# Second attention: masks added by VectorE, output projection in three fp32r products four heads late, first rotations spread over head 0

## The chip, the cores and the metric

The kernel runs on the eight cores of one Trainium2 chip. Each core computes its own share of the work, and nothing is exchanged between them in the part that is changed. The time of a run is the device time of the slowest core in microseconds (us). The engines of a core are TensorE (PE, with its weight loads as PEld), VectorE (DVE), ScalarE (ACT), GpSimd (POOL) and SyncE (SP), which here only issues transfers.

## What is computed

The reference is a chain of two layers: a small attention with 16 heads of width 16, a second attention with 16 heads of width 128 followed by a mixture of experts, a state-space layer, and a second mixture of experts. The change is in the second attention:

```
q = h @ wq + bq ; k = h @ wk + bk ; v = h @ wv + bv      # 16 heads of 128
q = q * cos + rotate_half(q) * sin                       # and k alike
scores = q @ k.T / sqrt(128) ; scores = where(causal, scores, min)
out = softmax(scores) @ v                                # per head
return concat(heads) @ wo + bo
```

A core works on 512 positions, held as NT = 4 tiles of 128.

## The kernel before, in words

The second attention is one block in which every engine has its own program, written out by hand, and the engines meet only at semaphores. It runs over 16 heads (B_H) and, in each head, over four steps (NT), so 64 steps s; step i of a head handles query tile i against the keys 0 to i, so its scores are 128, 256, 384 or 512 columns wide.

A product between two activations or of an activation and a weight is done either as one f32 product or, more often, as three fp32r products: each operand is split into a high part (ScalarE copies it with rounding to fp32r, a name ending in _h) and a low part (GpSimd subtracts, a name ending in _l), and high by high, high by low and low by high are accumulated.

TensorE, per step: `scores(s)` makes three fp32r products into one of two PSUM banks `sc` and a fourth, bf16 product of the mask with the identity, which adds the causal mask (L662). Then, at i = 0 and 1, `project(h + 2, i)` makes the queries (c = 0) or keys (c = 1) of the head after next, with six 512-wide fp32r products; at i = 2 `values(...)` makes half of the values of a pair of heads with twelve 256-wide fp32r products; at i = 3 `weigh(h - 1)` multiplies the transposed probabilities by the values. `turn(s - 3)` transposes the probabilities of three steps ago. `out_project(h - 2, t)` multiplies head h - 2's output, `b_attT`, by that head's rows of `b_wo` in f32 (L689), two tiles at i = 0, one at i = 1 and one at i = 2. Its first tile waits for ScalarE's `out_head(h - 2)` (L752), which empties the bank `ob` and adds the bias at i = 0 of the same head.

VectorE, per step: it waits for the scores, takes the row maximum (L841, `b_nmax`), takes the reciprocal of the sum of the step before (L845), and makes pieces of the rotation of head h + 2 (L821: 128 partitions; L825: two halves of 64), three pieces for c = 0 and three for c = 1, spread over four steps. The rotations of heads 0 and 1 stand ahead of step 0. A `project` for a bank waits until the three pieces of its former contents are made, and `values` at i = 2 waits until all three c = 0 pieces of head h + 2 are made (semaphore `b_parts`).

ScalarE, per step: exponential with the maximum as bias (L774), normalisation (L780), copy of the transposed probabilities (L788), and the high parts of the rotated heads (L759), of the values' weights (L738) and of the projection weights (L733). GpSimd adds up the two halves of a rotation (L870), makes the low part of a rotated head (L877), of the values' weights (L889) and of the projection weights (L883). SyncE prefetches `b_wqk` and `b_wv` for one head or pair at a time and, at h = 2, all of `b_wo` in one 2 MB transfer.

## Time and profile before

| | before |
|---|---|
| median of 3 runs | 539.92 us (539.05 to 571.58) |
| profiled execution, its own time | 538.74 us |
| its span on the slowest core (core 7) | 536.7 us |
| spans of the other cores | 527.7 to 536.4 us |
| PE busy, whole span | 435.4 us (81%) |
| DVE / ACT / POOL busy | 308.6 / 314.9 / 207.7 us |

The second attention begins near 115 us and its last product is over near 329 us. In the rows a time is the start of an instruction from the span's start and its duration; in a row of several instructions the duration reaches from the first start to the last end. Matmuls overlap in the record: each has about 0.16 us of it after the next one has begun, so the cost of a product is the distance between two starts. An f32 product appears as two records.

### The profile page before, as it was taken

The page shows a single profiled execution, that of the slowest core. Times are in us where ns is not written, and L with a number is a line of the kernel's source. Part 1 is how long each engine was busy: PE and PEld are TensorE (multiplying, and loading weights), DVE is VectorE, ACT ScalarE, POOL GpSimd, SP SyncE. Part 2 cuts the span into 40 slices and gives each one's busy share as a digit, 9 for nine tenths or more (in the row PEclk, how much of TensorE's full clock was granted, in tenths as well). Part 3 has the DMA queues.
Part 4 walks back from the last instruction along what each step waited for, and adds up shares of the span by engine and source line. Part 5 has one row for each costly group of instructions (what it writes and reads, how often), then busy time and mean ns, then how long its engine had stood idle before and what let it go on. Part 6 is the DMA issues. An engine that isn't in the chain of part 4 may idle for free. (4 is left out here: it accounts for less than half of the span.)

```text
span 536.7 us, 7765 instructions; the slowest of 8 cores (527.7 to 536.7 us)
## 1 busy us (share of the span) xinstructions
PE 435.4 (81%) x2546; PEld 319.2 (59%) x2546; DVE 308.6 (57%) x729; ACT 314.9 (59%) x754; POOL 207.7 (39%) x173
## 2 busy tenths in 40 slices
PE   3999998758799999999999875797486387776696
PEld 1565656646577777777777653686333265553354
DVE  0566566457655555555555214688566888886421
ACT  1657758213677777676777660432237799997221
POOL 1000000308856655654665201034100879896000
PEclk9989889978899999999999899589588589999599
DMA  7600000026101121010100000400395000000000
GB/s 211 184 2 2 1 2 1 1 56 220 40 22 39 27 73 39 21 59 21 40 1 1 1 1 0 158 0 1 96 296 216 0 1 1 2 2 0 0 1 10
DMA packets 16027, 24.81 MB, mean 46 GB/s; under 512 B 4431, under 2 KB 8531, under 8 KB 15732
## 3 DMA queue, kind: packets, MB, share of 16 engines
q1 hardware_dynamic: 15988, 24.32, 14.6%
q8 instruction: 21, 0.34, 0.3%
q14 instruction: 18, 0.15, 0.1%
HBM read 24.18 MB, written 0.13 MB: 45 GB/s over the span
## 5 line engine op out<-in xcount | busy, mean ns | idle before, releaser
L841 DVE TENSOR_REDUCE b_nmax<-psum 128x1 f32<-128x128 f32 (+1 forms) x64 | 31.4, 491 | 65.9 <-PE psum L662 65.8
L877 POOL TENSOR_TENSOR b_qk_l<-b_qk,b_qk_h 128x512 fp32r<-128x512 f32 x32 | 41.2, 1290 | 54.5 <-ACT b_qk_h L759 54.5
L774 ACT ACTIVATE b_pr<-psum,b_nmax 128x128 f32<-128x128 f32 (+1 forms) x64 | 33.8, 528 | 40.0 <-DVE b_nmax L841 40.0
L1307 PEld LDWEIGHTS psum<-c_diag,c_duT 128*128 128x128 f32 x256 | 32.7, 205 | 30.5 <-ACT c_diag L1389 24.3
L1307 PE MATMUL psum<-c_diag,c_duT 128*128 128x128 f32 x256 | 35.5, 295 | 18.5 <-ACT c_diag L1389 13.1
L825 DVE SCALAR_TENSOR_TENSOR b_part<-psum,b_bqk,b_rope 64x512 f32<-64x512 f32 x64 | 48.0, 750 | 2.1
L870 POOL TENSOR_TENSOR b_qk<-b_part 128x512 f32<-128x512 f32 x32 | 40.9, 1281 | 9.3 <-DVE b_part L825 9.3
L1563 POOL TENSOR_TENSOR c_dbu<-c_du,c_bs 128x512 f32<-128x512 f32 x32 | 40.3, 1279 | 7.2 <-ACT c_bs L1381 6.2
L689 PE MATMUL psum<-b_wo,b_attT 128*128 128x256 f32 x128 | 36.5, 393 | 6.3 <-ACT b_attT L752 6.3
L558 POOL TENSOR_TENSOR b_wqk_l<-b_wqk,b_wqk_h 128x512 fp32r<-128x512 f32 x2 | 2.5, 1261 | 96.5 <-ACT b_wqk_h L469 96.5
L518 DVE TENSOR_REDUCE a_nmax<-psum 128x2 f32<-128x256 f32 (+3 forms) x32 | 26.3, 821 | 21.5 <-PE psum L345 21.0
L821 DVE SCALAR_TENSOR_TENSOR b_part<-psum,b_bqk,b_rope 128x512 f32<-128x512 f32 x32 | 23.8, 742 | 25.0 <-PE psum L629 24.9
L458 ACT ACTIVATE a_pr<-psum,a_nmax 128x128 f32<-128x128 f32 (+3 forms) x64 | 33.2, 524 | 5.9 <-DVE a_nmax L518 5.4
L780 ACT ACTIVATE b_pr<-b_pr,b_rsum 128x128 f32<-128x128 f32 (+1 forms) x64 | 35.4, 553 | 0.0
L627 PE MATMUL psum<-xh,b_wqk_h 128*128 128x512 f32 x64 | 29.9, 467 | 5.8 <-POOL b_wqk_l L883 5.8
L659 PE MATMUL psum<-b_qk_h 128*128 128x128 f32 (+1 forms) x64 | 30.0, 469 | 1.9 <-POOL b_qk_l L877 1.4
L670 PE MATMUL psum<-ident,b_pr 128*128 128x128 f32 x160 | 28.6, 277 | 2.2 <-ACT scratch L788 1.5
L354 PE MATMUL psum<-ident,a_pr 128*128 128x128 f32 x160 | 26.3, 299 | 4.6 <-DVE a_prT L525 4.5
L759 ACT ACTIVATE b_qk_h<-b_qk 128x512 fp32r<-128x512 f32 x32 | 20.0, 626 | 12.3 <-POOL b_qk L870 12.3
L689 PEld LDWEIGHTS psum<-b_wo,b_attT 128*128 128x128 f32 x128 | 21.1, 192 | 9.5 <-ACT b_attT L752 8.4
L629 PE MATMUL psum<-xl,b_wqk_h 128*128 128x512 f32 x64 | 26.6, 415 | 0.0
L628 PE MATMUL psum<-xh,b_wqk_l 128*128 128x512 f32 x64 | 26.5, 414 | 0.0
(268 smaller groups left out, 1228.7 us busy)
## 6 DMA issues: line engine op xcount, KB each, us to landing
b_wqk<-in_b_wqk SPq DMA_DIRECT2D x16, 256.0 KB, 2.7
d_up<-in_d_wup SPq DMA_DIRECT2D x8, 512.0 KB, 11.5
b_wv<-in_b_wv SPq DMA_DIRECT2D x8, 256.0 KB, 2.6
b_wo<-in_b_wo SPq DMA_DIRECT2D x1, 2048.0 KB, 11.2
d_dn<-in_d_wdn SPq DMA_DIRECT2D x8, 256.0 KB, 11.4
a_wqkv<-in_a_wqkv SPq DMA_DIRECT2D x4, 384.0 KB, 5.7
b_rope<-in_b_rope SPq DMA_DIRECT2D x1, 1024.0 KB, 8.6
m_up<-in_m_wup SPq DMA_DIRECT2D x4, 256.0 KB, 3.6
```

Of the source, the lines that this page charges most:

```text
L458: act.activation(pr[s % 6][:, 0:w], sc_of(u, n)[:, 0:w], ACT.Exp, bias=nmax[:, s:s + 1], scale=1.0, accum_out=ssum[:, s:s + 1]).then_inc(s ...
L627: pe.matmul(x[:, :], wh, xh[:, kt, :], start=(kt == 0), stop=False)
L659: pe.matmul(sc[s % 2][:, 0:w], q_h[:, i * P:w], k_h[:, 0:w], start=True, stop=False)
L689: pe.matmul(total(t), attT[h % 3][:, t * P:(t + 1) * P], wo[:, h, :], start=False, stop=(h == B_H - 1 and t % 2 == 1)).then_inc(sem("b_opr ...
L774: act.activation(pr[s % (LAG + 1)][:, 0:w], sc[s % 2][:, 0:w], ACT.Exp, bias=nmax[:, s:s + 1], scale=1.0, accum_out=ssum[:, s:s + 1]).then ...
L780: act.activation(p, p, ACT.Copy, scale=rsum[:, s - 1:s]).then_inc(sem("b_pr"), 1)
L825: ins = v.scalar_tensor_tensor(out=t[lo:lo + half_p, 1, :], in0=xb[c][hi:hi + half_p, :], scalar=bqk[lo:lo + half_p, c, 1, h:h + 1], in1=r ...
L841: v.tensor_reduce(nmax[:, s:s + 1], sc[s % 2][:, 0:w], AX.X, ALU.max, negate=True).then_inc(sem("b_max"), 1)
L870: pool.tensor_tensor(qk[c][:, :], part[c][:, 0, :], part[c][:, 1, :], ALU.add).then_inc(sem("b_qk"), 1)
L877: pool.tensor_tensor(qk_l[h % 2][c][:, :], qk[c][:, :], qk_h[h % 2][c][:, :].bitcast(F32), ALU.subtract).then_inc(sem("b_qk_lo"), 1)
L1307: ins = pe.matmul(TURNED[r % 3][:, j * P:(j + 1) * P], duT[k][:, j * P:(j + 1) * P], diag[n % 2][:, j, :], start=True, stop=True)
L1563: pool.tensor_tensor(dbu[r % 4][:, :], du[:, m, :], bs[n % 2][:, :], ALU.mult).then_inc(sem("c_dbu"), 1)
```

## The change

In the second attention:

- The mask product leaves TensorE. VectorE adds the mask to the last 128 columns of the scores in PSUM, waits for its own write and then takes the maximum.
- The output of a head is kept as a high part (`att_h`, ScalarE, in place of `attT`) and a low part (`att_l`, VectorE, `out_low`, one 512-wide instruction reading `ob`). `b_wo` comes in eight transfers of 256 KB, one per pair of heads, each waited for by SyncE on the split of the pair before, and is split by ScalarE and GpSimd (`split_wo`, once per two heads). `out_project` makes three fp32r products per tile in place of one f32 product, and does so for head h - 4 instead of h - 2.
- The rotations of head 1 move from ahead of step 0 into steps 0 to 2, and those of heads 2 and 3 follow in steps 3 to 7. On TensorE `project(2, 0)` and `project(2, 1)` move from steps 0 and 1 to steps 2 and 3; on ScalarE `split_head(1, .)` moves the same way.
- Elsewhere two sets of load semaphores are merged into one each (`a_w`, `d_weights`), with the same transfers ahead of the same consumers.

```diff
-                        pe.matmul(sc[s % 2][:, 0:w], q_l[:, i * P:w], k_h[:, 0:w], start=False, stop=False)
-                        pe.matmul(sc[s % 2][:, i * P:w], ident_bf[:, :], mask_bf[:, :],
+                        pe.matmul(sc[s % 2][:, 0:w], q_l[:, i * P:w], k_h[:, 0:w],
                                   start=False, stop=True).then_inc(sem("b_scores"), 1)
...
                         if h:
-                            pe.wait_ge(sem("b_out"), h)
+                            pe.wait_ge(sem("b_out_lo"), h)
...
-                        if t == 0 and h == 0:
-                            pe.wait_ge(sem("b_wo"), 16)
-                        pe.matmul(total(t), attT[h % 3][:, t * P:(t + 1) * P], wo[:, h, :],
-                                  start=False, stop=(h == B_H - 1 and t % 2 == 1)).then_inc(sem("b_oproj"), 1)
+                            pe.wait_ge(sem("b_out_lo"), h + 1)
+                            pe.wait_ge(sem("b_wo_lo"), h // 2 + 1)
...
+                        pe.matmul(total(t), x_h, w_h, start=False, stop=False)
+                        pe.matmul(total(t), x_h, w_l, start=False, stop=False)
+                        pe.matmul(total(t), x_l, w_h, start=False,
+                                  stop=(h == B_H - 1 and t % 2 == 1)).then_inc(sem("b_oproj"), 1)
...
                         scores(s)
-                        if i < 2 and h + 2 < B_H:
+                        if h == 0:
+                            if i >= 2:
+                                project(2, i - 2)
+                        elif i < 2 and h + 2 < B_H:
                             project(h + 2, i)
...
-                        if h >= 2 and i < 3:
+                        if h >= 4 and i < 3:
                             for t in ((0, 1), (2,), (3,))[i]:
-                                out_project(h - 2, t)
-                    turn(B_STEPS - 3)
-                    turn(B_STEPS - 2)
-                    for t in range(NT):
-                        out_project(B_H - 2, t)
-                    turn(B_STEPS - 1)
+                                out_project(h - 4, t)
+                    for n in range(LAG):
+                        turn(B_STEPS - LAG + n)
+                        for t in range(NT):
+                            out_project(B_H - 4 + n, t)
...
+                    def split_wo(p):
+                        act.wait_ge(sem("b_wo"), 16 * (p + 1))
+                        if p >= 2:
+                            act.wait_ge(sem("b_oproj"), NT * 2 * (p - 1))
+                        act.activation(wo_h[p % 2][:, :, :], wo[:, :, :], ACT.Copy).then_inc(sem("b_wo_hi"), 1)
...
+                        if i == 3 and h % 2 == 1 and h < B_H:
+                            split_wo(h // 2)
...
+                    FIRST = [(h, c, piece) for h in (1, 2, 3) for c in range(2) for piece in range(3)]
+
+                    def rotations(h, i):
+                        if h < 2:
+                            s = NT * h + i
+                            n = (0, 2, 4, 6, 8, 11, 14, 17, 18)
+                            return FIRST[n[s]:n[s + 1]]
+                        return [(h + 2, c, piece) for c, piece in ROTATE[i]] if h + 2 < B_H else []
+
+                    def out_low(h):
+                        v.wait_ge(sem("b_out"), h + 1)
+                        if h >= 3:
+                            v.wait_ge(sem("b_oproj"), NT * (h - 2))
+                        v.scalar_tensor_tensor(out=att_l[h % 3][:, :], in0=ob[:, :], scalar=bv[:, h:h + 1],
+                                               in1=att_h[h % 3][:, :].bitcast(F32), op0=ALU.add,
+                                               op1=ALU.subtract).then_inc(sem("b_out_lo"), 1)
...
                             v.wait_ge(sem("b_scores"), s + 1)
+                            last = sc[s % 2][:, w - P:w]
+                            own.mark(v.tensor_tensor(last, last, mask_bf[:, :], ALU.add))
+                            own.sync()
                             v.tensor_reduce(nmax[:, s:s + 1], sc[s % 2][:, 0:w], AX.X, ALU.max,
...
+                            for head, c, piece in rotations(h, i):
+                                rotate(head, c, (piece,))
+                            if i == 0 and h >= 2:
+                                out_low(h - 2)
```

GpSimd's program stays in its order, with `split_wo` added at the end of each odd head.

What VectorE meets at the start of the attention, before: head 1's rotations (after head 0's), then steps 0 and 1 with pieces of head 2.

```order
L821 SCALAR_TENSOR_TENSOR b_part0<-psum,b_bqk,b_rope 128x512 [waits b_qk,b_proj]
L825 SCALAR_TENSOR_TENSOR b_part0<-psum,b_bqk,b_rope 64x512 x2
L821 SCALAR_TENSOR_TENSOR b_part1<-psum,b_bqk,b_rope 128x512 [waits b_qk,b_proj]
L825 SCALAR_TENSOR_TENSOR b_part1<-psum,b_bqk,b_rope 64x512 x2
L841 TENSOR_REDUCE b_nmax<-psum 128x1 [waits b_scores]
L821 SCALAR_TENSOR_TENSOR b_part0<-psum,b_bqk,b_rope 128x512 [waits b_qk,b_proj]
L841 TENSOR_REDUCE b_nmax<-psum 128x1 [waits b_scores]
L845 RECIPROCAL b_rsum<-b_ssum 128x1 [waits b_exp]
```

The same place now: steps 0, 1 and 2, and the pieces are head 1's.

```order
L879 TENSOR_TENSOR psum<-psum,mask_bf 128x128 [waits b_scores]
L881 TENSOR_REDUCE b_nmax<-psum 128x1 [waits v_own]
L843 SCALAR_TENSOR_TENSOR b_part0<-psum,b_bqk,b_rope 128x512 [waits b_qk,b_proj]
L847 SCALAR_TENSOR_TENSOR b_part0<-psum,b_bqk,b_rope 64x512
L879 TENSOR_TENSOR psum<-psum,mask_bf 128x128 [waits b_scores]
L881 TENSOR_REDUCE b_nmax<-psum 128x1 [waits v_own]
L885 RECIPROCAL b_rsum<-b_ssum 128x1 [waits b_exp]
L847 SCALAR_TENSOR_TENSOR b_part0<-psum,b_bqk,b_rope 64x512
L843 SCALAR_TENSOR_TENSOR b_part1<-psum,b_bqk,b_rope 128x512 [waits b_qk,b_proj]
L879 TENSOR_TENSOR psum<-psum,mask_bf 128x128 [waits b_scores]
L881 TENSOR_REDUCE b_nmax<-psum 128x1 [waits v_own]
L885 RECIPROCAL b_rsum<-b_ssum 128x1 [waits b_exp]
```

The maximum of step 0 moved ahead of head 1's six pieces, and the last of them now stand behind the wait for the scores of step 2.

VectorE in the first two steps of head 2, now (before, the masks and the row with `b_att_l0` are not there and the rest is in the same order):

```order
L879 TENSOR_TENSOR psum<-psum,mask_bf 128x128 [waits b_scores]
L881 TENSOR_REDUCE b_nmax<-psum 128x1 [waits v_own]
L885 RECIPROCAL b_rsum<-b_ssum 128x1 [waits b_exp]
L843 SCALAR_TENSOR_TENSOR b_part0<-psum,b_bqk,b_rope 128x512 [waits b_qk,b_proj]
L867 SCALAR_TENSOR_TENSOR b_att_l0<-psum,b_bv,b_att_h0 128x512 [waits b_out]
L879 TENSOR_TENSOR psum<-psum,mask_bf 128x128 [waits b_scores]
L881 TENSOR_REDUCE b_nmax<-psum 128x1 [waits v_own]
L885 RECIPROCAL b_rsum<-b_ssum 128x1 [waits b_exp]
L847 SCALAR_TENSOR_TENSOR b_part0<-psum,b_bqk,b_rope 64x512 x2
```

The row with `b_att_l0` is `out_low`: it waits for ScalarE's `out_head` and stands ahead of the two halves (L847) that `values` waits for.

SyncE's transfers, now, from the second pair's weights on; before, the row with `b_wo` is not there:

```order
L607 DMA b_wqk0<-in_b_wqk 128x512 [waits b_wqk_lo]
L610 DMA b_wv<-in_b_wv 128x512 [waits b_wv_lo]
L619 DMA b_wo<-in_b_wo 128x2x256 [waits b_wo_lo]
L607 DMA b_wqk1<-in_b_wqk 128x512 [waits b_wqk_lo]
L607 DMA b_wqk0<-in_b_wqk 128x512 [waits b_wqk_lo]
```

The next head's projection weights are now queued behind the wait for the split of `b_wo`.

## Rows read from the trace of the kernel before

**Rows 1.** Stretch; busy us (count) of PE, PEld, DVE, ACT, POOL; clock; transfers.
```profile
120.00:150.00 30.00, 24.69 (x123) 19.58 (x122) 21.16 (x38) 16.24 (x40) 24.04 (x21) 0.89 0.38 122
...
180.00:210.00 30.00, 29.20 (x168) 23.35 (x167) 17.57 (x36) 21.98 (x53) 17.06 (x14) 1.00 0.11 36
```

**Rows 2.** Timeline of VectorE: the maximum of step 0, heads 2 and 14.
```profile
150.67 0.29 DVE L841 TENSOR_REDUCE b_nmax<-psum 128x1 f32<-128x128 f32 x1 [1.26 <-PE psum L662]
...
296.87 0.29 DVE L841 TENSOR_REDUCE b_nmax<-psum 128x1 f32<-128x128 f32 x1 [1.14 <-PE psum L662]
```

**Rows 3.** Timeline of TensorE in head 6 (start, duration, idle before and releaser).
```profile
201.43 1.13 PE L689 MATMUL psum<-b_wo,b_attT 128*128 128x256 f32 x4 [0.40 <-ACT b_attT L752]
...
202.75 0.23 PE L662 MATMUL psum<-mask_bf,ident_bf 128*128 128x128 bf16 x1
202.79 0.48 PE L627 MATMUL psum<-xh,b_wqk_h 128*128 128x512 f32 x1
203.11 0.39 PE L628 MATMUL psum<-xh,b_wqk_l 128*128 128x512 f32 x1
203.34 0.39 PE L629 MATMUL psum<-xl,b_wqk_h 128*128 128x512 f32 x1
...
206.26 0.28 PE L646 MATMUL psum<-b_wv_h,xl 128*128 128x256 f32 x1
206.38 0.28 PE L644 MATMUL psum<-b_wv_h,xh 128*128 128x256 f32 x1
```

**Rows 4.** Timeline of VectorE and ScalarE in head 6.
```profile
199.41 0.29 DVE L841 TENSOR_REDUCE b_nmax<-psum 128x1 f32<-128x128 f32 x1 [1.14 <-PE psum L662]
...
199.73 0.37 ACT L774 ACTIVATE b_pr<-psum,b_nmax 128x128 f32<-128x128 f32 x1 [0.40 <-DVE b_nmax L841]
...
200.70 0.68 ACT L752 ACTIVATE b_attT<-psum,b_bv 128x512 f32<-128x512 f32 x1
...
203.02 0.42 DVE L841 TENSOR_REDUCE b_nmax<-psum 128x1 f32<-128x256 f32 x1 [1.42 <-PE psum L662]
...
203.54 1.53 DVE L825 SCALAR_TENSOR_TENSOR b_part<-psum,b_bqk,b_rope 64x512 f32<-64x512 f32 x2
```

**Rows 5.** Groups by line and form: busy, mean ns, idle before and releaser.
```profile
L825 DVE SCALAR_TENSOR_TENSOR b_part<-psum,b_bqk,b_rope 64x512 f32<-64x512 f32 x64 | 48.0, 750 | 2.1
...
L542 DVE TENSOR_TENSOR pre<-psum,res 128x256 f32<-128x256 f32 x4 | 1.7, 425 | 3.7 <-PE psum L403 3.7
```

**Rows 6.** Timelines of GpSimd and TensorE at the change from head 6 to 7.
```profile
210.61 1.28 POOL L883 TENSOR_TENSOR b_wqk_l<-b_wqk,b_wqk_h 128x512 fp32r<-128x512 f32 x1
...
211.94 0.50 PE L627 MATMUL psum<-xh,b_wqk_h 128*128 128x512 f32 x1 [0.40 <-POOL b_wqk_l L883]
212.27 0.39 PE L628 MATMUL psum<-xh,b_wqk_l 128*128 128x512 f32 x1
```

**Rows 7.** Timelines of TensorE, then GpSimd, at the start of the attention.
```profile
127.18 0.33 PE L659 MATMUL psum<-b_qk_h 128*128 128x128 f32 x1 [1.40 <-POOL b_qk_l L877]
...
138.93 0.50 PE L627 MATMUL psum<-xh,b_wqk_h 128*128 128x512 f32 x1 [2.80 <-POOL b_wqk_l L883]
...
139.93 0.63 PE L627 MATMUL psum<-xh,b_wqk_h 128*128 128x512 f32 x1
140.36 0.63 PE L628 MATMUL psum<-xh,b_wqk_l 128*128 128x512 f32 x1
...
150.29 0.27 PE L661 MATMUL psum<-b_qk_h,b_qk_l 128*128 128x128 f32 x1
...
140.08 2.79 POOL L915 TENSOR_TENSOR pre<-res,b_bo 128x256 f32<-128x256 f32 x4
```

**Rows 8.** Transfers by line: engine, count, size, median us from issue to landing.
```profile
b_wqk<-in_b_wqk SPq DMA_DIRECT2D x16, 256.0 KB, 2.7
```

**Rows 9.** Timelines of TensorE and VectorE in head 14 and at the end.
```profile
298.89 1.13 PE L689 MATMUL psum<-b_wo,b_attT 128*128 128x256 f32 x4 [1.55 <-ACT b_attT L752]
...
328.66 0.42 DVE L854 TENSOR_TENSOR pre<-psum,pre 128x256 f32<-128x256 f32 x1 [10.43 <-PE psum L689]
```

More of the change, by code:

```diff
@@ L375, in _ @@
                     keys(0)
-                    for g in range(1, A_GROUPS):
-                        pe.wait_ge(sem(f"a_w{g}"), 16)
+                    pe.wait_ge(sem("a_w"), 16 * (A_GROUPS - 1))
                     values(0)
@@ L571, in build_program @@
         with lay:
-            wo = sb("b_wo", [P, B_H, D], ctx=lay)
+            wo = sb("b_wo", [P, 2, D], ctx=lay)
+            wo_h, wo_l = ([sb(f"b_wo_{n}{i}", [P, 2, D], F32R, ctx=lay) for i in range(2)] for n in "hl")
             part = [sb(f"b_part{c}", [P, 2, S], ctx=lay) for c in range(2)]
@@ L579, in build_program @@
             prT = [sb("b_prT", [P, NT, S], ctx=lay)[:, :, :], scratch[:, :].rearrange("p (j s) -> p j s", j=NT)]
-            attT = [sb(f"b_attT{i}", [P, S], ctx=lay) for i in range(3)]
+            att_h, att_l = ([sb(f"b_att_{n}{i}", [P, S], F32R, ctx=lay) for i in range(3)] for n in "hl")
             none_bf = sb("b_none", [P, P], BF16, ctx=lay)
@@ L585, in build_program, with wo_pair @@
             sc, tp, ob, xb, acc = bank[0:2], bank[2], bank[3], bank[4:6], bank[6:8]
+            def wo_pair(p):
+                return a["b_wo"][2 * p * P:2 * (p + 1) * P, :].rearrange("(h p) n -> p h n", p=P)
             def total(t):
@@ L846, in _ @@
                         if h < B_H:
-                            for c, piece in ROTATE[i]:
-                                if h + 2 < B_H:
-                                    rotate(h + 2, c, (piece,))
+                            for head, c, piece in rotations(h, i):
+                                rotate(head, c, (piece,))
+                            if i == 0 and h >= 2:
+                                out_low(h - 2)
+                    out_low(B_H - 2)
+                    out_low(B_H - 1)
                     v.wait_ge(sem("b_hb"), NT)
@@ L884, in split_qk, with split_wo @@
                                            wqk_h[h % 2][:, :, :, :].bitcast(F32), ALU.subtract).then_inc(sem("b_wqk_lo"), 1)
+                    def split_wo(p):
+                        pool.wait_ge(sem("b_wo_hi"), p + 1)
+                        if p >= 2:
+                            pool.wait_ge(sem("b_oproj"), NT * 2 * (p - 1))
+                        pool.tensor_tensor(wo_l[p % 2][:, :, :], wo[:, :, :], wo_h[p % 2][:, :, :].bitcast(F32),
+                                           ALU.subtract).then_inc(sem("b_wo_lo"), 1)
                     def split_v(i):
@@ L897, in _ @@
                     split_qk(2)
-                    for c in range(2):
-                        add_up(1, c)
                     for h in range(B_H):
+                        if h == 0:
+                            add_up(1, 0)
+                            add_up(1, 1)
                         if h + 1 < B_H:
@@ L911, in _ @@
                             add_up(h + 2, 1)
+                        if h % 2 == 1:
+                            split_wo(h // 2)
                         if h == 0:
```

32 lines of the change are left out of this document (19 added, 13 removed).

## The prediction

> **What bounds the kernel now.** I looked first at the busy time of each engine in stretches of the attention. In its middle TensorE is busy for 29.2 of 30 us and no other engine for more than 22; in its first 30 us it is busy for 24.7 [rows 1]. Then at the pace: the maximum of step 0 comes at 150.67 in head 2 and at 296.87 in head 14 [rows 2], so twelve heads take 146.2 us, 12.18 each. Then at TensorE's timeline inside a head, to see what the 12.18 us are made of. What counts is the distance between starts. A 512-wide fp32r product takes 0.23 us (203.11 to 203.34), a 256-wide one 0.115 (206.26 to 206.38, eleven such in a row), an f32 product of 256 columns is two records of 0.22, 0.43 us. The mask starts at 202.75 and the second product behind it at 203.11: 0.36, less 0.23 for the first, leaves 0.13 for a mask [rows 3]. By these spacings a head has 2.77 us of projection, 1.91 of scores, 0.50 of masks, 1.38 of values, 1.08 of transposes, 2.15 of weighing and 1.73 of output projection: 11.52 us. The other 0.66 is one stall: L689 waits for ScalarE's `b_attT`, 0.40 us of idle record [rows 3]; with the 0.16 by which records overlap and 0.10 that its first product is slower, 0.66. So TensorE is the bound, with one stall per head set by the chain maximum, exponential, normalisation, `out_head`.
>
> **What the change removes.** Per head on TensorE: four masks, 0.50; four tiles of output projection from 0.43 to 3 x 0.115 = 0.345, so 0.35; and the stall, 0.66, since a head's output is now two heads old when it is used. TensorE's own work falls to 10.68 us. If nothing else waited that would be 1.5 us per head.
>
> **What it adds to VectorE.** The mask add has no row of its own. The reduction over the same 128 columns of PSUM takes 0.29 [rows 4], and an add of PSUM and SBUF over 256 columns 0.425 [rows 5], which less 128 columns (the reductions' 0.42 less 0.29 [rows 4]) is 0.29 too. I take 0.29 and 0.04 for the wait on its own write, 0.33. Bounds: 0.23 (half of the 256-column row, and the wait free) and 0.65 (the fixed part of 0.16 paid twice more, since this one also writes PSUM). `out_low` is shaped as L825, 0.75 [rows 5].
>
> The trace's row says that 128 columns cost 0.29 us, more than half of it fixed. The Trainium skill ("VectorE: DVE Perf Modes", section on the TRN2 errata) gives a fixed 120 cycles plus one per element for a PSUM source and advises tiles of at least 512 elements; its 0.26 us is an estimate that would make the sum some 0.8 us smaller, and its advice speaks against four 128-wide adds per head.
>
> **Where that lies in a head.** Zero is the end of step 0's scores. The mask and the maximum are over at 0.65; the exponential starts 0.03 later and `out_head` 0.97 after it (199.73 to 200.70, [rows 4]), so at 1.66, ending at 2.34. `out_low` follows on VectorE, free at 3.16. TensorE has made the scores of step 1 by 2.64 (projection 1.39, transposes 0.22, two tiles 0.69, scores 0.35), so VectorE comes 0.5 us late to them. Mask 0.33, maximum 0.34, reciprocal 0.18 and the two halves, 1.53 [rows 4], end at 5.55. `values` needs those halves and TensorE has room for it at 5.06; it gets going 0.15 after its release, the distance at L883 and L627 (record 211.94, next start 212.27, less 0.23) [rows 6]. It starts at 5.70: a new stall of 0.64. Before, the halves were over at 205.07 [rows 4] and `values` began at about 205.6 (its sixth record starts at 206.26 [rows 3]), so there was cover of 0.5 us, and now it is gone. The rest of the head is 5.6 us, and the head lasts 11.3.
>
> **The head after an even one.** In even heads GpSimd splits the values' weights ahead of the projection weights. L883 ends at 211.88 and TensorE's projection starts at about 212.04, a stall of 0.40 in the record [rows 6] and 0.61 counted as above, which the wait for `b_attT` swallows (it had no idle time in that head, and heads 2 to 14 all take 12.17 to 12.19). GpSimd's time there is tied to step 2's transposes, while TensorE arrives 0.34 us earlier (two masks and the cheaper tile), so the stall is 0.93 and nothing swallows it: `out_low` waits for the first piece, which waits for that projection. VectorE's step 1 starts at 3.93, the halves end at 6.32, `values` starts at 6.47, and the head lasts 12.05. A pair takes 23.33 us against 24.36: 1.03 won in place of 3.0. Heads 4 to 13 are five pairs: -5.15 us. Heads 2 and 3 have no output projection yet, but the chain through VectorE is the same: 11.1 and 12.0, -1.25 us.
>
> `split_wo` costs ScalarE about 0.6 (as it does now for 512 columns) at step 3 of odd heads and GpSimd 1.28, as L883 [rows 6]. ScalarE is done before the next maximum, GpSimd some 1.3 us before the next head's high part comes. I cost them at nothing; without that cover each costs its own length every second head, 4 to 9 us in all. SyncE now holds the next `b_wqk` back until GpSimd's split, about 2 us into the even head; landing takes 2.7 [rows 8], with the `b_wo` pair ahead of it up to 4.5, and ScalarE needs it about 9 us into the head. Covered by 2.5 us.
>
> **The start.** Until scores(0) at 127.18 nothing moves. Before, the longest stall, 2.80, was in front of `project(3, 0)` at 138.93 [rows 7]. Now follow head 1, at 0.78 us a piece, 0.65 to 1.05 for mask and maximum and 0.18 for a reciprocal. Its pieces are made at 128.4 to 130.0, 130.9 to 132.4 and 133.4 to 135.0, between masks and maxima. `project(2, 1)` can start at 135.05. GpSimd adds head 1 up by 136.3 and makes its low parts after ScalarE's high parts, which moved to steps 2 and 3, by 139.35. So scores(4) starts at 139.45. Only then may VectorE make the last piece of head 2's c = 0, over at about 142.0. Behind it GpSimd has three instructions of 1.28 in a row (add, values' weights, L883), until 145.8; its `pre` adds, 2.79 now at 140.08 [rows 7], come behind and delay nothing that TensorE waits for. `project(3, 0)` starts there: TensorE has been idle for 5.5 us. scores(5) come behind it, and the last piece of head 2 behind those; so `project(3, 1)` waits 1.9 us more, and `values` in step 6 another 2.0, for head 3's third piece, which stands behind the maximum of step 6. scores(8) end at 159.2 where the clock stays full. In the trace the products behind the 2.80 us of idle time are 0.43 apart in place of 0.23, the lower of the two clock levels (1.2 GHz) [rows 7]; twice as long a gap should have at least that behind it: 160.8. Before, they ended at 150.57 [rows 7]. The start loses 10.2 us, 8.6 to 11.
>
> The Trainium skill ("TensorE: Matmul & The Clock Gate", section "Why this matters for your kernels") warns that a pause between bursts of products brings the lower clock back; the trace agrees at 139.9.
>
> **The end.** In head 14 the stall for `b_attT` is 1.55 us [rows 9] and part of the products run at half clock. By the same chain as above, without projections, the head lasts about 10.2 in place of 12.35: -2.15. In the last head and behind it TensorE has four heads of output projection to make instead of two, of which three fill waits; the chain gains `out_low` (0.75) and two masks, and the first tiles are 0.2 cheaper. VectorE's first addition, at 328.66 [rows 9], comes 0.6 later by that count.
>
> Sum: +10.2 - 1.25 - 5.15 - 2.15 + 0.6 = +2.25 us. On the profiled execution's 538.74 that is 541.0. It is 1.2 us under the median of the runs, so the median is as good a base; the difference lies within the range.
>
> **The rivals.**
> A. TensorE stays the bound in the middle: VectorE is in time with the halves, because the mask is cheap or the order of waits is kinder. For: it is busy for only 17.6 of 30 us [rows 1], 7.1 per head, and with 2.07 us more it has 1.5 left of 10.7. Against: the chain above is latency, not load. Without the `values` stall a pair takes 22.3 us, 2.05 less than before: another 6 us, 535. Without the stall at L883 too, 529.5.
> B. The start loses little, 3 us, because the first maximum now comes ahead of head 1's pieces and the stalls overlap. For: TensorE had over 5 us of stalls there already. Against: three dependent waits on VectorE's in-order steps. That gives 534. Both A and B: 528 or less.
> C. The mask add is dear: VectorE becomes the bound. It delays `out_head` and step 1 alike, so each 0.1 us costs 0.2 per head over twelve heads, 2.4 us, and 0.3 at the start. From 0.65 us on it decides: 550. At 0.75 VectorE works 9.2 + 1.7 us per head, past TensorE's 10.7, and the kernel is at 552. Against: nothing in the trace shows a 128-wide instruction above 0.3.
> D. SyncE's held-back `b_wqk` lands late, over 7 us after the split in place of 4.5. Seven times 1 to 2 us: 548 to 555. Against: the transfers' share is 0.11 there [rows 1].
>
> **Numbers.** A run can tell about 2% from no change, here 10.8 us. My forecast, 536 to 546, has 0.56; A 0.14, of which 0.03 under 529; B 0.13, with 0.04 under 529 together with A; C 0.10, half of it above 551; D 0.07, half above 551. That makes 0.07 faster, 0.84 within 2% and 0.09 slower. The range leaves out the outer halves: 531 to 550.
>
> **What would show it.** In the new profile: heads 4 to 13 at 11.3 and 12.05 us in turn, mean near 11.7 (11.2 means A, above 12.2 means C); L651 idle about 0.6 us before `values`, released by VectorE; no idle time before the output projection in the middle; a mask add of 0.29; at the start one idle stretch of over 5 us before `project(3, 0)`, and the first maximum of head 2 near 160.9. A pace of 10.7 us per head, or the head-2 maximum before 154, would make the prediction wrong.

## The result, and the profile after

| | before | after |
|---|---|---|
| median of 5 runs each | 539.92 us (539.05 to 571.58) | 545.95 us (543.27 to 546.41) |
| profiled execution, its own time | 538.74 us | 545.95 us |
| span of the slowest core | 536.7 us (core 7) | 544.0 us (core 5) |
| mean granted clock of that core | 0.907 | 0.886 |

The ratio after to before is 1.010 (95% interval 1.007 to 1.013): slower by 1%, which is within the 2%. Forecast were 541.0 us, 531 to 550, and no change of over 2% with a chance of 0.84. Range and chances held; the point was 5 us low. Some runs of either kernel, like the one of 571.58 us, are slower as a whole, with the cores of a die at a lower granted clock, and the ratio is formed without them.

From the profile's page of the kernel after:

```profile
span 544.0 us, 7903 instructions; the slowest of 8 cores (532.2 to 544.0 us)
...
L879 DVE TENSOR_TENSOR psum<-psum,mask_bf 128x128 f32<-128x128 f32 x64 | 19.0, 297 | 46.5 <-PE psum L668 46.2
```

Where the 7.3 us of span went, by the third scores product (L661, now L668) of chosen steps on the slowest core of each; the tail ends at VectorE's first addition to `pre`:

| stretch | before | after | change | forecast |
|---|---|---|---|---|
| ahead of scores(0) | 127.5 | 127.8 | +0.3 | 0 |
| scores(0) to scores(8) | 22.83 | 37.87 | +15.04 | +10.2 |
| heads 2 and 3 | 24.36 | 23.01 | -1.35 | -1.25 |
| heads 4 to 13 | 121.83 | 115.75 | -6.08 | -5.15 |
| head 14 | 12.35 | 9.90 | -2.45 | -2.15 |
| tail | 19.83 | 20.62 | +0.79 | +0.6 |
| rest of the kernel | 208.0 | 209.0 | +1.0 | 0 |

The last row is scatter: it is the same program in both kernels, and over the cores it runs from 204.4 to 208.3 before and from 203.7 to 209.1 after, by where low-clock stretches fall.

The start first, in TensorE's timeline of the kernel after (core 5), to be held against [rows 7]:

```profile
127.51 0.33 PE L666 MATMUL psum<-b_qk_h 128*128 128x128 f32 x1 [1.46 <-POOL b_qk_l L920]
...
131.95 0.77 PE L634 MATMUL psum<-xh,b_wqk_h 128*128 128x512 f32 x1 [1.70 <-DVE b_part L847]
...
140.58 0.47 PE L666 MATMUL psum<-b_qk_h 128*128 128x128 f32 x1 [2.73 <-POOL b_qk_l L920]
...
146.83 0.80 PE L634 MATMUL psum<-xh,b_wqk_h 128*128 128x512 f32 x1 [5.34 <-POOL b_wqk_l L926]
147.43 0.63 PE L635 MATMUL psum<-xh,b_wqk_l 128*128 128x512 f32 x1
147.85 0.63 PE L636 MATMUL psum<-xl,b_wqk_h 128*128 128x512 f32 x1
...
152.38 0.47 PE L634 MATMUL psum<-xh,b_wqk_h 128*128 128x512 f32 x1 [1.79 <-DVE b_part L847]
...
157.78 0.55 PE L651 MATMUL psum<-b_wv_h,xh 128*128 128x256 f32 x1 [1.92 <-DVE b_part L847]
158.13 0.42 PE L652 MATMUL psum<-b_wv_l,xh 128*128 128x256 f32 x1
158.35 0.42 PE L653 MATMUL psum<-b_wv_h,xl 128*128 128x256 f32 x1
...
165.66 0.28 PE L668 MATMUL psum<-b_qk_h,b_qk_l 128*128 128x128 f32 x1
```

One idle stretch of 5.34 us stands in front of `project(3, 0)`, with 1.70, 2.73, 1.79 and 1.92 at the other places. Behind the longest and the last the distances are those of the half clock: 0.42 between 512-wide products (147.43 to 147.85) and 0.22 between 256-wide ones, against 0.23 and 0.115 [rows 3]. GpSimd, in front of the longest idle stretch, has the three instructions in a row:

```profile
143.08 1.26 POOL L913 TENSOR_TENSOR b_qk<-b_part 128x512 f32<-128x512 f32 x1 [2.55 <-DVE b_part L847]
144.30 1.26 POOL L939 TENSOR_TENSOR b_wv_l<-b_wv,b_wv_h 128x512 fp32r<-128x512 f32 x1
145.52 1.26 POOL L926 TENSOR_TENSOR b_wqk_l<-b_wqk,b_wqk_h 128x512 fp32r<-128x512 f32 x1
```

Busy time by stretch (columns as in [rows 1]), after:

```profile
127.00:167.00 40.00, 25.20 (x88) 19.42 (x89) 20.69 (x44) 15.00 (x41) 21.17 (x20) 0.66 0.05 13
...
180.00:210.00 30.00, 27.97 (x166) 22.88 (x165) 22.78 (x52) 23.32 (x58) 20.24 (x16) 1.00 0.14 44
```

and the same start in the kernel before:

```profile
127.00:151.00 24.00, 19.91 (x94) 15.60 (x95) 15.85 (x32) 13.77 (x37) 20.11 (x19) 0.86 0.17 55
```

TensorE's mean granted clock over the start fell from 0.86 to 0.66. Between scores(0) and scores(8) it ran at 1.2 GHz for 6.8 us before and for 27.3 us after.

In the middle VectorE's maxima of step 0 give the pace (heads 3 to 7, after; head 2's, not shown, comes at 166.30, for 160.9 in the forecast):

```profile
177.44 0.29 DVE L881 TENSOR_REDUCE b_nmax<-psum 128x1 f32<-128x128 f32 x1
...
189.31 0.29 DVE L881 TENSOR_REDUCE b_nmax<-psum 128x1 f32<-128x128 f32 x1
...
200.54 0.29 DVE L881 TENSOR_REDUCE b_nmax<-psum 128x1 f32<-128x128 f32 x1
...
212.44 0.29 DVE L881 TENSOR_REDUCE b_nmax<-psum 128x1 f32<-128x128 f32 x1
...
223.72 0.29 DVE L881 TENSOR_REDUCE b_nmax<-psum 128x1 f32<-128x128 f32 x1
```

An even head takes 11.23 to 11.28 us, an odd one 11.87 to 11.90, where each took 12.18 [rows 2]. What TensorE waits for in them:

```profile
217.64 0.36 PE L651 MATMUL psum<-b_wv_h,xh 128*128 128x256 f32 x1 [0.25 <-DVE b_part L847]
...
224.00 0.50 PE L634 MATMUL psum<-xh,b_wqk_h 128*128 128x512 f32 x1 [0.65 <-POOL b_wqk_l L926]
```

These are the two stalls that were forecast, and there is none in front of the output projection.

### The profile page after: what moved, and what is told of

The parts are those of the page before. It is cut to its first block and busy times, and to the rows that moved or that the text cites. A ratio compares the mean times of both kernels' runs of the same rounds, so it can differ in the third digit from the quotient of the medians.

```text
span 544.0 us, 7903 instructions; the slowest of 8 cores (532.2 to 544.0 us)
## 1 busy us (share of the span) xinstructions
PE 430.5 (79%) x2546; PEld 320.1 (59%) x2546; DVE 335.2 (62%) x809; ACT 317.8 (58%) x762; POOL 218.0 (40%) x181
## 5 line engine op out<-in xcount | busy, mean ns | idle before, releaser
L1360 PEld LDWEIGHTS psum<-c_diag,c_duT 128*128 128x128 f32 x256 | 32.6, 205 | 30.5 <-ACT c_diag L1442 24.3
L913 POOL TENSOR_TENSOR b_qk<-b_part 128x512 f32<-128x512 f32 x32 | 41.1, 1285 | 23.3 <-DVE b_part L847 23.1
L1360 PE MATMUL psum<-c_diag,c_duT 128*128 128x128 f32 x256 | 35.5, 295 | 18.5 <-ACT c_diag L1442 13.2
L847 DVE SCALAR_TENSOR_TENSOR b_part<-psum,b_bqk,b_rope 64x512 f32<-64x512 f32 x64 | 48.0, 750 | 2.1
L879 DVE TENSOR_TENSOR psum<-psum,mask_bf 128x128 f32<-128x128 f32 x64 | 19.0, 297 | 46.5 <-PE psum L668 46.2
L634 PE MATMUL psum<-xh,b_wqk_h 128*128 128x512 f32 x64 | 28.6, 447 | 12.9 <-POOL b_wqk_l L926 9.4
L666 PE MATMUL psum<-b_qk_h 128*128 128x128 f32 (+1 forms) x64 | 23.1, 361 | 5.0 <-POOL b_qk_l L920 4.2
L676 PEld LDWEIGHTS psum<-ident,b_pr 128*128 128x128 f32 x160 | 20.6, 145 | 9.2 <-ACT b_pr L798 4.9
```

What stands on the lines that cost most here:

```text
L634: pe.matmul(x[:, :], wh, xh[:, kt, :], start=(kt == 0), stop=False)
L676: ins = pe.transpose(tp[:, j * P:(j + 1) * P], pr[s % (LAG + 1)][:, j * P:(j + 1) * P], ident[:, :])
L847: ins = v.scalar_tensor_tensor(out=t[lo:lo + half_p, 1, :], in0=xb[c][hi:hi + half_p, :], scalar=bqk[lo:lo + half_p, c, 1, h:h + 1], in1=r ...
L913: pool.tensor_tensor(qk[c][:, :], part[c][:, 0, :], part[c][:, 1, :], ALU.add).then_inc(sem("b_qk"), 1)
L1360: ins = pe.matmul(TURNED[r % 3][:, j * P:(j + 1) * P], duT[k][:, j * P:(j + 1) * P], diag[n % 2][:, j, :], start=True, stop=True)
```

## The experiments

They ran on three other chips. There the kernel before took 556.0, 560.3 and 557.3 us (medians). The granted clock was 0.81 wherever it was not at the half in the start of the attention (but for two cores of `e8_best`, the last experiment, which were at 1.00), and for a part of its middle, on most cores for most of it; in the first pair of profiles no core showed that level there. So the paces of heads are compared at equal granted clock, and starts, scores(0) to scores(8), with the time that a core spent at the half clock in them beside. First the same two programs there, each in one stretch of 30 us of core 4 (after, then before; columns as above):

```profile
200.00:230.00 30.00, 30.00 (x160) 25.62 (x159) 19.39 (x45) 21.48 (x54) 17.91 (x16) 0.81 0.18 54
```

```profile
200.00:230.00 30.00, 29.68 (x143) 23.41 (x142) 14.33 (x30) 19.28 (x47) 14.57 (x12) 0.81 0.10 28
```

**The kernel after again, and before again.**

> The changed kernel itself, to stand beside its variants on the same chip. About 1% over the kernel before. If TensorE's granted clock in the middle is 1.0, heads 4 to 13 take 115.8 us; if it is 0.81, as in some of the cores of the first four experiments, about 123.5. The start, scores(0) to scores(8), takes 37 to 39 us.

> The kernel before, traced on the chip of the experiments. Where the granted clock is 1.0, scores(0) to scores(8) take 22.8 us and heads 4 to 13 take 121.8; where it is 0.81 in the middle, TensorE's own work exceeds the chain for the head's output and they take 130 to 135. The ratio of two runs of one kernel is 1.00.

After: 558.3 us, 0.994 of before (0.986 to 1.002). Its start takes 36.0 to 38.6 us, heads at the full clock 11.21 to 11.29 and 11.86 to 11.94 in turn, at 0.81 12.49 and 12.71. Before: start 23.0 to 24.3, heads 12.17 to 12.19 at the full clock and 13.96 at 0.81. So start and pace are the kernels' own; at 0.81 the pair gains 2.7 us (27.91 to 25.20) in place of 1.2, which pays for the start. Four maxima of before: the first two are 13.96 apart, at 0.81, and the last two 12.18, at 1.00:

```profile
219.08 0.29 DVE L841 TENSOR_REDUCE b_nmax<-psum 128x1 f32<-128x128 f32 x1 [1.70 <-PE psum L662]
...
233.04 0.29 DVE L841 TENSOR_REDUCE b_nmax<-psum 128x1 f32<-128x128 f32 x1 [1.70 <-PE psum L662]
...
300.28 0.29 DVE L841 TENSOR_REDUCE b_nmax<-psum 128x1 f32<-128x128 f32 x1 [1.14 <-PE psum L662]
...
312.46 0.29 DVE L841 TENSOR_REDUCE b_nmax<-psum 128x1 f32<-128x128 f32 x1 [1.14 <-PE psum L662]
```

The starts of the kernel after are an experiment of their own, since the cores of one execution differ only in the clock (the rows with fillers are of `e4_fill`, below; what is not at the half clock is at 1.00 on the first chip and at 0.81 on the others):

| kernel, cores | half clock in the start | start |
|---|---|---|
| after, first chip, cores 0, 2, 4, 7 | 23.9 us | 36.6 to 36.7 us |
| after, first chip, cores 1, 3, 5, 6 | 27.3 us | 37.8 to 37.9 us |
| after again, core 2 | 13.7 us | 36.0 us |
| after again, cores 4, 5 | 20.5 us | 36.5 us |
| after again, cores 0, 1, 3, 6, 7 | 27.3 us | 38.5 us |
| with fillers, cores 0, 4 | 13.7 us | 36.4 and 36.7 us |
| with fillers, cores 1, 3, 6 | 10.2 us | 35.2 us |
| with fillers, cores 2, 5 | 6.8 us | 34.9 us |
| with fillers, core 7 | 6.8 us | 34.0 us |

The Trainium skill ("TensorE: Matmul & The Clock Gate", Part 1, "Seeing it yourself") describes a level of 13/16 on a die of which three cores run dense matmuls. These chips agree (0.81) on most cores; the first pair of profiles, with all eight cores as busy, does not (1.00 [rows 1]), nor do cores 4 and 5 of `e8_best`, which stay at 1.00 through the middle too.

**The order of the first rotations: taken out of the change, and put alone into before.** `e1_rot` is the kernel after with the rotations of heads 0 and 1 ahead of step 0 and `project(2, .)` in steps 0 and 1 again:

```diff
-                        if h == 0:
-                            if i >= 2:
-                                project(2, i - 2)
-                        elif i < 2 and h + 2 < B_H:
+                        if i < 2 and h + 2 < B_H:
                             project(h + 2, i)
...
-                    for c in range(2):
-                        rotate(0, c, range(3))
+                    for h in range(2):
+                        for c in range(2):
+                            rotate(h, c, range(3))
```

> The changed kernel with the first rotations, projections and splits back in their old places (head 1 rotated ahead of step 0, project(2, .) in steps 0 and 1); masks and projection stay changed. My theory: the 15 us that the first two heads lose are all due to that order on VectorE. From scores(0) to scores(8) then take 22 to 24 us again in place of 37.9, heads 4 to 13 keep 11.57 us each, and the kernel takes 530 to 532. Rival: the loss comes from the masks and out_low loading VectorE and from SyncE's held-back transfers; then at least half of it stays, 538 or more.

`e10_rotnew` is the kernel before with that edit reversed (the new `FIRST` and `rotations`, and nothing else of the change):

> The kernel before with only the new order of the first rotations, projections and splits; masks, output projection and transfers of b_wo as before. My theory: this order alone costs 12 to 15 us at the start and nothing elsewhere, so the kernel is 12 to 15 us slower than before (ratio 1.022 to 1.027); a stretch at half clock of over 20 us appears between scores(0) and scores(8). Rival (it needs the mask adds on VectorE too): 6 us or less.

Measured: `e1_rot` 543.3 us against 556.0 of before, start 23.5 to 25.3 us, the half clock for 3.4 to 10.2 us of it. `e10_rotnew` 566.8 against 557.3, start 35.0 to 36.0 us, 12 longer than before's 23.0 to 24.3, heads as before. The clock over the start, in `e1_rot` (core 4) and `e10_rotnew` (core 2):

```profile
132.00:156.00 24.00, 19.09 (x82) 15.02 (x82) 17.91 (x39) 13.74 (x36) 19.99 (x19) 0.77 0.09 22
```

```profile
122.00:158.00 36.00, 23.87 (x89) 18.07 (x89) 17.82 (x33) 13.80 (x35) 19.83 (x18) 0.63 0.10 28
```

In the start the order put alone costs 12 us, and taken out of the change it gives back 12 to 13 (`e3_f32`, with the start of the kernel after on the same chip, has 36.0 to 38.6). The whole time of `e10_rotnew` grew by 9.5 us and not by the 12 to 15 expected: most cores spent some 10 us less at 0.81 behind the start than before does, which by the paces of its heads is 1.5 us; the rest is not accounted for. The rest of the change, by `e1_rot`, is worth about 2.3% there.

**How much of it is the clock.** `e4_fill` is the kernel after with 28 products around scores(4) whose result nobody reads:

```diff
+                    def fill(n):
+                        for _ in range(n):
+                            pe.matmul(ob[:, :], ident_bf[:, :], ident_bf[:, :].unsqueeze(1).to_broadcast([P, NT, P]),
+                                      start=True, stop=True)
...
+                        if s == 4:
+                            fill(8)
                         scores(s)
+                        if s == 4:
+                            fill(20)
```

> The changed kernel with 8 and 20 products of 512 columns that nobody reads, ahead of and behind the scores of step 4, where TensorE has nothing to do for 2.7 and 5.3 us. Nothing else changes. My theory: 4 to 5 of the 15 us lost at the start are the lower clock level (27.3 us of half clock between scores(0) and scores(8) in place of 6.8); with TensorE busy the low stretches shrink to 14 us or less and the start gets 3 to 5 us shorter: 541 to 543. Rival (the waits alone cost it, the clock level hides in them): no difference, or slower by what the fillers stick out.

```profile
136.09 5.43 PE L692 MATMUL psum<-ident_bf 128*128 128x512 bf16 x20
...
141.61 0.55 PE L634 MATMUL psum<-xh,b_wqk_h 128*128 128x512 f32 x1
...
122.00:159.00 37.00, 29.86 (x114) 20.20 (x115) 20.70 (x44) 14.63 (x39) 20.84 (x20) 0.73 0.06 14
```

Measured: 552.7 us. The rows are of core 1: the fillers cover the 5.3 us in front of `project(3, 0)`, which starts 5.98 us after scores(4) (135.63, not shown) as against 6.25 in the kernel after. So the waits stayed, and the start takes 34.0 to 36.7 us. `e3_f32` (below), with the same start on the same chip, takes 36.0 to 38.6. On core 1 it is 35.2 against 38.6, with 10.2 us at the half clock against 27.3: 3.4 us of the loss are clock alone. The other waits still lowered it, so this is a lower bound of the clock's part. The table gives a second estimate: with fillers and 6.8 us at the half clock the start takes 34.0 to 34.9 us, before with the same 6.8 us 24.1 to 24.3 (`b_before`). Some 10 us of the 15 are thus the waits, whatever the clock, and 4 to 5 the clock.

**The mask back on TensorE.** `e2_mask`, the kernel after with:

```diff
+                        pe.matmul(sc[s % 2][:, 0:w], q_l[:, i * P:w], k_h[:, 0:w], start=False, stop=False)
+                        pe.matmul(sc[s % 2][:, i * P:w], ident_bf[:, :], mask_bf[:, :],
                                   start=False, stop=True).then_inc(sem("b_scores"), 1)
...
-                            own.mark(v.tensor_tensor(last, last, mask_bf[:, :], ALU.add))
-                            own.sync()
```

> The changed kernel with the mask back on TensorE as a bf16 product. My theory: TensorE gets 0.5 us per head more, VectorE's chain up to the halves gets 0.66 shorter, the stall ahead of the values vanishes, and a pair of heads takes about the same as now (23.0 against 23.1). With slightly shorter waits at the start the kernel takes 543 to 546. Rival (moving the masks is what wins time in the middle): a pair takes 24 us and the kernel 551.

555.2 us against 556.0. At the full clock (core 4) heads take 11.22 and 11.91, the pair 23.13, as in the kernel after (23.15):

```profile
211.07 0.29 DVE L879 TENSOR_REDUCE b_nmax<-psum 128x1 f32<-128x128 f32 x1 [1.14 <-PE psum L669]
...
222.29 0.29 DVE L879 TENSOR_REDUCE b_nmax<-psum 128x1 f32<-128x128 f32 x1 [1.14 <-PE psum L669]
...
234.20 0.29 DVE L879 TENSOR_REDUCE b_nmax<-psum 128x1 f32<-128x128 f32 x1 [1.14 <-PE psum L669]
```

At 0.81 the pair takes 26.02 against 25.20. Moving the mask gains nothing at the full clock and 0.4 us per head at 0.81. With the mask back there is no wait in front of `values` (its first product starts 0.04 us behind the mask's) and the head is as long: what TensorE saves by the move it then waits for VectorE's halves. As for the start, it is 33.3 to 35.9 us without it, for 36.0 to 38.6 with it; on cores with the same 13.7 us at the half clock 34.6 to 35.0 for 36.0, so VectorE's adds cost about 1.2 us there and the clock the rest.

**The f32 output projection, still four heads late.** `e3_f32`, without low parts and `split_wo`, and with `b_wo` in one transfer again:

```diff
-                        pe.matmul(total(t), x_h, w_h, start=False, stop=False)
-                        pe.matmul(total(t), x_h, w_l, start=False, stop=False)
-                        pe.matmul(total(t), x_l, w_h, start=False,
+                        pe.matmul(total(t), attT[h % 3][:, t * P:(t + 1) * P], wo[:, h, :], start=False,
                                   stop=(h == B_H - 1 and t % 2 == 1)).then_inc(sem("b_oproj"), 1)
```

> The changed kernel with the output projection back to one f32 product per tile, all of b_wo in one transfer and no low part, but still four heads late. My theory: TensorE gets 0.35 us per head more, out_low no longer delays the halves, the stall ahead of the values goes, a pair takes 22.9 us against 23.1, and the kernel takes 543 to 546, no different from the changed one: the gain in the middle is the stall for the head's output, not the cheaper products. Rival (the three products are the gain): a pair takes 23.8 and the kernel 550.

557.0 us against 556.0. At the full clock (core 5) heads take 11.17 and 12.03, the pair 23.20; at 0.81 26.06. Again nothing at the full clock, and 0.4 us per head at 0.81.

**The output projection four heads late, alone.** `e9_lag` is the kernel before with:

```diff
-                        if h >= 2 and i < 3:
+                        if h >= 4 and i < 3:
                             for t in ((0, 1), (2,), (3,))[i]:
-                                out_project(h - 2, t)
+                                out_project(h - 4, t)
...
```

and the four heads that are left over projected behind the last step, as in the kernel after.

> The kernel before with only the output projection four heads late instead of two, still one f32 product per tile and the mask on TensorE. My theory: this alone gives what the changed kernel wins in the middle at the full clock, a pair of heads in 23.0 to 23.4 us instead of 24.36, plus 2 us in head 14; 7 to 9 us under before. Rival (the cheaper products or the masks are the gain): 24 us a pair and under 3 us won.

550.5 us against 557.3, 0.991 (0.985 to 0.997). A pair takes 23.65 us at the full clock and 27.02 at 0.81, so 0.7 and 0.9 less than before (expected were 23.0 to 23.4 at the full clock); the maxima of core 4 at 1.00:

```profile
212.92 0.29 DVE L840 TENSOR_REDUCE b_nmax<-psum 128x1 f32<-128x128 f32 x1 [1.14 <-PE psum L662]
...
225.04 0.29 DVE L840 TENSOR_REDUCE b_nmax<-psum 128x1 f32<-128x128 f32 x1 [1.14 <-PE psum L662]
...
236.57 0.29 DVE L840 TENSOR_REDUCE b_nmax<-psum 128x1 f32<-128x128 f32 x1 [1.14 <-PE psum L662]
```

The lag alone brings 0.7 of the 1.2 us that a pair gained at the full clock, and 0.9 of the 2.7 at 0.81.

**The two stalls in a head.** `e5_low` moves `out_low` behind the two halves of step 1, away from the wait of `values`; `e6_qk` lets ScalarE and GpSimd split the projection weights ahead of the values' weights:

```diff
-                            if i == 0 and h >= 2:
+                            if i == 1 and h >= 2:
                                 out_low(h - 2)
```

```diff
-                        if h % 2 == 0 and h < B_H - 2:
-                            split_v(h // 2 + 1)
                         if h + 3 < B_H:
                             split_qk(h + 3)
+                        if h % 2 == 0 and h < B_H - 2:
+                            split_v(h // 2 + 1)
```

> The changed kernel with out_low moved from step 0 to step 1 of a head, behind the two halves that the values wait for. My theory: the stall ahead of the values (0.64 in even heads, 0.46 in odd ones) goes, a pair of heads takes 22.3 us instead of 23.1 at the full clock, 4 to 5 us over the kernel; the start does not change. Rival (weigh now waits for out_low, or the stall for the projection weights grows by what is won): less than 1.5 us. At a granted clock of 0.81 TensorE is slower and the stall smaller, and the gain is under 2 us.

> The changed kernel with ScalarE and GpSimd splitting the projection weights ahead of the values' weights in even heads. My theory: the 0.93 us in front of every second head's projection go, of which the stall ahead of the values takes 0.2 back; a pair takes 22.4 instead of 23.1 at the full clock, and project(3, 0) at the start comes 1.3 us earlier: 4 to 6 us together. Rival (the values' weights then come late and TensorE waits there): no gain, and idle time in front of the values released by GpSimd.

`e5_low`: 557.6 us, 0.995 of before (0.988 to 1.003), the same as the kernel after beside it. Heads at the full clock 11.2 and 12.19, a pair 23.4, not less. In even heads the wait ahead of `values` fell from 0.41 us to 0.16, but `weigh` now waits for ScalarE's copy of the transposed probabilities and lost the same 0.25. TensorE came earlier to GpSimd, and waited there longer, in odd heads:

```profile
298.65 0.50 PE L634 MATMUL psum<-xh,b_wqk_h 128*128 128x512 f32 x1 [0.78 <-POOL b_wqk_l L926]
```

`e6_qk`: 554.7 us, 0.986 (0.978 to 0.994). Heads 11.22 and 11.23, so the odd one has lost its 0.65; at 0.81 all take 12.49. The start is shorter too (35.7 to 35.8 us), as one of the three instructions on GpSimd in front of `project(3, 0)` is gone. `e12_lagqk`, `e9_lag` with this edit as well:

> The kernel before with the output projection four heads late and the projection weights split ahead of the values' weights. My theory: with both waits gone TensorE's own work is the pace, 11.55 to 11.75 us a head at the full clock against 12.18; 8 to 11 us under before, but 3 to 5 us behind the version with old rotations, three products, out_low behind the halves and the same split order (11.21 a head). Rival (the three products and masks on VectorE add nothing here either): 11.2 us a head and no difference from that version.

546.5 us against 557.3, heads 11.50 to 11.53, start 21.8 to 23.1 us for 23.2 to 24.5 in `e9_lag`. The wait that the lag had left in odd heads goes in that kernel too. Beside `e6_qk` (11.22) it shows what masks and three products are worth once both waits are gone: 0.3 us per head at the full clock, and 1.0 at 0.81 (13.51 to 12.49).

**The three put together.** `e8_best` is the kernel after with the edits of `e1_rot`, `e5_low` and `e6_qk`:

> The changed kernel with the first rotations in their old order, out_low behind the halves, and the projection weights split first. My theory: start 22 to 24 us instead of 37.9, heads 4 to 13 at 10.7 to 10.9 us each at the full clock (107 to 109 instead of 115.8), so 20 to 24 us under the changed kernel and 3 to 4% under the kernel before. Rival (another wait takes over in the middle, on ScalarE or in VectorE's last step): heads at 11.3 or more and 16 us or less won.

539.8 us against 560.3 of before on the same chip: 3.7% less, and under the kernel after (558.3). Its maxima on core 4, at the full clock, and one stretch of that core:

```profile
208.89 0.29 DVE L873 TENSOR_REDUCE b_nmax<-psum 128x1 f32<-128x128 f32 x1
...
220.11 0.29 DVE L873 TENSOR_REDUCE b_nmax<-psum 128x1 f32<-128x128 f32 x1
...
231.33 0.29 DVE L873 TENSOR_REDUCE b_nmax<-psum 128x1 f32<-128x128 f32 x1
...
200.00:230.00 30.00, 30.00 (x176) 23.94 (x175) 24.03 (x53) 23.67 (x60) 21.08 (x17) 1.00 0.15 46
```

Every head takes 11.20 to 11.22 us (10.7 to 10.9 were expected, and 20 to 24 us under the kernel after in place of 18.5), and the record shows no idle time of TensorE. That is not yet its own work: a wait shorter than the 0.16 us by which records overlap leaves no idle time. Two are left in each head. The same core around `values` and `weigh` (`scratch` holds the transposed probabilities of every other head, in place of `b_prT`):

```profile
212.16 1.53 DVE L842 SCALAR_TENSOR_TENSOR b_part<-psum,b_bqk,b_rope 64x512 f32<-64x512 f32 x2
...
213.51 0.34 PE L668 MATMUL psum<-b_qk_h,b_qk_l 128*128 128x384 f32 x1
213.84 0.36 PE L651 MATMUL psum<-b_wv_h,xh 128*128 128x256 f32 x1
...
216.29 0.58 ACT L803 ACTIVATE scratch<-psum 128x512 f32<-128x512 f32 x1
216.55 0.39 PE L668 MATMUL psum<-b_qk_h,b_qk_l 128*128 128x512 f32 x1
216.92 0.30 PEld L686 LDWEIGHTS psum<-scratch,b_val 128*128 128x128 f32 x2 [0.41 <-ACT scratch L803]
```

`values` starts 0.33 us behind a product worth 0.17, right after VectorE's halves, so it waited 0.16. `weigh` starts 0.38 behind one worth 0.23, right after ScalarE's copy, and its second record comes 0.53 behind the first, for 0.43 in the kernel after: 0.25 more. On the cores at 0.81 neither delay is there, and a head takes 12.49. The start takes 20.6 us on this core, 22.9 to 23.4 on those at 0.81.

## Why the prediction came out as it did

**The start: right waits, the clock too small. This is the step that failed.** scores(4) were put at 139.45 and came at 140.58; the idle stretch ahead of `project(3, 0)` at 5.5 (5.34), the two behind it at 1.9 and 2.0 (1.79 and 1.92). With a full clock scores(8) were to end at 159.2, and 1.6 us were added for "at least" what stood behind the gap of 2.80 before [rows 7]. They came at 165.66, 6.5 us behind the full-clock count (0.3 of it from ahead of scores(0)). I let the clock come back for good after each gap; the trace shows it low for 27.3 of 37.9 us, in three stretches. By the distances above, 24 projection products at 0.20 more and 12 of `values` at 0.10 more are 6.0 us if all run at the lower level, which would account for nearly all of the 6.5. The runs bear the size out in part: the same program takes 1.25 us more for 3.4 us more at the half clock (table), filling the longest gap gave back 3.4, and the comparison at 6.8 us of half clock leaves 4 to 5 for the clock, and some 10 for the waits, of which 8.6 were counted. The step "twice as long a gap should have at least that behind it: 160.8" was the wrong end of a bound used as a value. All of it at the lower level makes 165.2, and with that the same sum gives 545.4; that it meets the 545.95 so closely is in part luck, since the clock was not low throughout. `e10_rotnew` and `e1_rot` show that the order of the rotations is all but about 1 us of the longer start.

**The middle: right in kind.** The two stalls were named with their releasers, the alternation of even and odd heads came as forecast (11.25 and 11.89 for 11.3 and 12.05), and the pair at 23.15 for 23.33. The stall for the projection weights measured 0.81 counted between starts, for 0.93. The stall ahead of `values` measured 0.41 in even heads and 0.17 in odd ones, for 0.64 and 0.46.

**"TensorE's own work falls to 10.68 us": nearly so, but most of the saving is waited away.** `e12_lagqk`, with TensorE's work of before and both long waits gone, takes 11.50 to 11.53 us per head, the 11.52 that were counted. `e8_best` takes 11.21, of which 0.16 and 0.25 are the two delays above, so its own work is 10.8, an estimate. `e6_qk` gives the same: 11.22 less 0.41 ahead of `values`. In the same way the four masks come out at 0.41 (even heads of `e2_mask` take 11.22 without a wait there) and the cheaper products at 0.30 (those of `e3_f32` take 11.17, with 0.07 of wait), for 0.50 and 0.35. So 0.7 us of work went, for 0.85, and at the full clock only 0.3 of it shows even when the long waits are gone: a product less ahead of `values` makes TensorE wait longer for VectorE's halves. At 0.81 the whole 1.0 us shows. This is also why `e2_mask` and `e3_f32` show either as worth nothing at the full clock. `e5_low` shows the stall ahead of `values` as worth nothing by itself, since ScalarE's copy is the next to wait for, and `e6_qk` that the other is worth 0.65 every second head. Of rival A (TensorE bound, a pair at 22.3) this leaves 22.45, reached with one edit; TensorE's own work in a pair, 21.6, was not reached at the full clock.

**The mask on VectorE** takes 0.297 us and 0.33 to the start of the maximum, as taken; rival C had no ground. The estimate of 0.26 by the Trainium skill ("VectorE: DVE Perf Modes", section on the TRN2 errata) is 0.04 short of it. **Rival D** stayed off: SyncE's transfers of `b_wqk` and `b_wo` landed in time, and no wait in the middle is released by one. The covers of `split_wo` held. **Rival B** is refuted: the start lost 15, not 3.

**End and tail**: head 14 -2.45 for -2.15, tail +0.79 for +0.6. The errors of all terms behind the start add up to about -1 us against +4.8 at the start; the other +1.3 are the parts of the program that did not change.

Open: which chain of VectorE and ScalarE holds a head of `e8_best` at 11.21, and how the low clock of the start splits over its gaps; filling each in turn was not tried.

## What to carry to other kernels

Follow the idle stretches that an edit makes where the pipeline fills, and cost the work behind them at the lower clock, not only the gap: here 10 us of waits came with 5 of clock. A saving on the bounding engine counts only up to the next wait in the same loop; look for that wait first (here a split queued behind another on GpSimd), since at the full clock one swap in the order of two splits was worth as much as the mask and the three products together (0.65 us of a pair for 0.5 to 0.6; at 0.81 it was 0.2 for 1.8 to 2.0). An engine without idle time in the record can still be waiting: compare the distance of two starts with the same product elsewhere. Undo a mixed change part by part: here the lag was good at either clock, masks and products mostly at 0.81, and the order of the rotations was bad enough to hide both.

## What the runs showed of the hardware

- A third level of the granted clock, 0.81, on three chips and not in the first pair of profiles. Products grew less than the clock fell: 512-wide fp32r ones start 0.263 us apart for 0.231, ×1.14 and not ×1.23, the two records of a 512-wide f32 product 0.52 for 0.43 (`weigh` in the kernel after), ×1.22. Three fp32r ones on core 4 of the kernel after again:

```profile
204.76 0.43 PE L635 MATMUL psum<-xh,b_wqk_l 128*128 128x512 f32 x1
205.03 0.43 PE L636 MATMUL psum<-xl,b_wqk_h 128*128 128x512 f32 x1
205.29 0.43 PE L634 MATMUL psum<-xh,b_wqk_h 128*128 128x512 f32 x1
```

The change gains more there (2.7 us per pair for 1.2), which would account for its ratio to before differing by chip: 1.010 (1.007 to 1.013) on the first, 0.994 (0.986 to 1.002) on another.
- A start with gaps of 1.5 to 5.3 us ran at 1.2 GHz for 27.3 of 37.9 us.
- A product that waits for VectorE starts 0.15 us behind the end of the releasing instruction (213.69 to 213.84 in `e8_best`), and less than 0.16 us of such a wait does not show as idle time.
- An in-place VectorE add in PSUM of 128 columns takes 0.297 us, as a reduction of 128 columns does (0.29).
